# Turning the probabilities of query blocks 6 and 7 by VectorE and DMA in place of TensorE

## The edit

The two heads of blocks 6 and 7 ("far", four units of a pair) are no longer turned by TensorE. ScalarE writes their exponentials in another order of columns, VectorE turns each unit in place in 32x32 squares (one instruction), and SyncE issues 16 DMA for each batch of two units, each moving one group of squares of 32 partitions and both heads (64 KB for block 7, 56 KB for block 6) to its place. The slots of the second half now run from block 7 down to block 4. The second half's product in the next pair moves from slots 3 to 5 to slots 5 to 7 and waits for all 32 transfers; outputs 0 and 1 move ahead of it, and the other fillers move with it. The weights of the last stage are loaded late, into buffers then free, to make room. What is left out of the diff below are the same waits renamed, the moves of ScalarE's and GpSimd's extra work to the new slots, and views of buffers.

```diff
 def block_of(u):
-    return u // 2
+    return u // 2 if u < T else UNITS - 5 - u // 2
+
+
+def far(u):
+    return block_of(u) >= 6
...
 def slot_jobs(g, u):
 
     pair, unit = turned_in(g, u)
-    names = [f"t{unit}_{c}" for c in range(pieces(unit))] if pair >= 0 else []
+    names = [f"t{unit}_{c}" for c in range(pieces(unit))] if pair >= 0 and not far(unit) else []
...
-    names += ["a_0"] * (u == 6 and nxt) + ["b_0"] * (u == 7 and nxt)
+    names += ["a_0"] * (u == 9 and nxt) + ["b_0"] * (u == 10 and nxt)
     if old:
-        names += {8: ["o_0", "o_1"], 9: ["o_2"], 10: ["o_3"], 11: ["o_4"], 13: ["o_5"], 14: ["o_6"], 15: ["o_7"]}.get(u, [])
+        names += {3: ["o_0"], 4: ["o_1"], 8: ["o_2"], 12: ["o_3"], 13: ["o_4"], 14: ["o_5"], 15: ["o_6", "o_7"]}.get(u, [])
     return names
...
-        probs_sb = sb("probs_sb", [P, 4, S])
+        probs_sb = sb("probs_sb", [P, 4, 6 * P])
+        far_sb = sb("far_sb", [P, 4, 4, 8 * 32])
         turned0 = sb("turned0", [P, 2, 4, BANK])
-        turned1 = sb("turned1", [P, 2, 8, BANK])
+        turned1 = sb("turned1", [P, 2, 4, 4, 8 * 32])
...
-        base_w = sb("base_w", [P, KD, D])
-        hr_w = sb("hr_w", [P, KD, HW])
-        up_w = sb("up_w", [P, D])
...
+        def score_pieces(u):
+
+            bank, n, w = 2 * (u % 2), pieces(u), width(u)
+            cuts = [0, BANK, w] if far(u) else [c * w // n for c in range(n + 1)]
+            return [(bank_ps[:, bank + c, 0:hi - lo], slice(lo, hi)) for c, (lo, hi) in enumerate(zip(cuts, cuts[1:]))]
...
+        def far_probs(u):
+            return far_sb[:, u - T, :, 0:32 * (block_of(u) + 1)]
+
+        def far_group(batch, a, b):
+
+            return far_sb[32 * a:32 * a + 32, 2 * batch:2 * batch + 2, b, 0:32 * (8 - batch)]
+
+        def far_home(batch, a, b):
+            return turned1[32 * b:32 * b + 32, :, 3 - batch, a, 0:32 * (8 - batch)]
...
             if i < 4:
                 return turned0[:, h, 0:i + 1, i * P:(i + 1) * P]
             lo, hi = (0, 4) if c == 0 else (4, i + 1)
-            return turned1[:, h, lo:hi, (i - 4) * P:(i - 3) * P]
+            return turned1[:, h, i - 4, :, :].rearrange("p a (j q) -> p j a q", q=32)[:, lo:hi, :, :]
+
+        def laid(o, unit, n):
+
+            if block_of(unit) < 4:
+                return o.rearrange("p (j q) -> p j q", j=n)
+            return o.rearrange("p (j a q) -> p j a q", j=n, q=32)
...
+            def move_far(n, batch):
+
+                sp.wait_ge(far_turned, 4 * n + 2 * batch + 2)
+                if n >= 1:
+                    sp.wait_ge(att_done, 2 * n)
+                for a in range(4):
+                    for b in range(4):
+                        sp.dma_start(far_home(batch, a, b), far_group(batch, a, b)).then_inc(far_moved[batch], 16)
...
+                if g == PAIRS - 1:
+                    n = KD * D
+                    sp.wait_ge(st_rot_lo, 2 * PAIRS)
+                    sp.wait_ge(job_done, done_at(g - 1, "m"))
+                    sp.dma_start(up_w, ffn_w[:, n + KD * HW:]).then_inc(ld_ffn, 16)
+                    sp.dma_start(hr_w, ffn_w[:, n:n + KD * HW].rearrange("p (k n) -> p k n", k=KD)).then_inc(ld_ffn, 16)
                 if g >= 1:
+                    move_far(g - 1, 1)
                     write_inverse(g - 1, 1)
                     read_inverse(g - 1, 1)
...
-                    n = KD * D
-                    sp.dma_start(base_w[:, :, :], ffn_w[:, 0:n].rearrange("p (k n) -> p k n", k=KD)).then_inc(ld_ffn, 16)
-                    sp.dma_start(hr_w[:, :, :], ffn_w[:, n:n + KD * HW].rearrange("p (k n) -> p k n", k=KD)
-                                 ).then_inc(ld_ffn, 16)
-                    sp.dma_start(up_w[:, :], ffn_w[:, n + KD * HW:]).then_inc(ld_ffn, 16)
                     sp.dma_start(bias_sb[:, :], bias.partition_broadcast(P).rearrange("p a s -> p (a s)")).then_inc(ld_ffn, 16)
                     sp.dma_start(rank_sb[:, :, :], rank_tab.rearrange("p (i e) -> p i e", e=NE)).then_inc(ld_ffn, 16)
                 if g + 1 < PAIRS:
                     turn_query(g + 1, 0, 0)
                     turn_query(g + 1, 0, 1)
+                if g == PAIRS - 1:
+                    sp.wait_ge(rope_set, 12 * PAIRS)
+                    sp.dma_start(base_w, ffn_w[:, 0:KD * D].rearrange("p (k n) -> p k n", k=KD)).then_inc(ld_ffn, 16)
                 write_inverse(g, 0)
                 read_inverse(g, 0)
+                move_far(g, 0)
...
+            move_far(PAIRS - 1, 1)
             write_inverse(PAIRS - 1, 1)
             read_inverse(PAIRS - 1, 1)
...
 
                 pe.wait_ge(act_freed, free_at(g, "t15_0"))
                 pe.wait_ge(dve_freed, free_at(g, "t15_1"))
+                for batch in range(2):
+                    pe.wait_ge(far_moved[batch], 16 * UNF * (n + 1))
                 pe.wait_ge(att_scaled, 2 * n + 1)
 
...
                     value_rows(0)
                     value_rows(1)
                 if u == 3 and old:
+                    output(g - 1, 0, g)
+                if u == 4 and old:
+                    output(g - 1, 1, g)
+                if u == 5 and old:
                     start_attend1(g - 1, g)
                     attend(g - 1, 1, 0, 2)
-                if u == 4 and old:
+                if u == 6 and old:
                     attend(g - 1, 1, 2, 4)
-                if u == 5 and old:
+                if u == 7 and old:
                     attend(g - 1, 1, 4, 8)
-                if u == 6 and nxt:
+                if u == 8 and old:
+                    output(g - 1, 2, g)
+                if u == 9 and nxt:
                     query(g + 1, 0, 0, g)
-                if u == 7 and nxt:
+                if u == 10 and nxt:
                     query(g + 1, 0, 1, g)
-                if u == 8 and old:
-                    output(g - 1, 0, g)
-                    output(g - 1, 1, g)
-                if u == 9 and old:
-                    output(g - 1, 2, g)
-                if u == 10 and old:
-                    output(g - 1, 3, g)
-                if u == 11 and old:
-                    output(g - 1, 4, g)
-                if u == 12:
+                if u == 11:
                     start_attend0(g, g)
                     attend(g, 0, 0, 2)
-                if u == 13:
+                if u == 12:
                     attend(g, 0, 2, 4)
+                if u == 12 and old:
+                    output(g - 1, 3, g)
                 if u == 13 and old:
+                    output(g - 1, 4, g)
+                if u == 14 and old:
                     output(g - 1, 5, g)
-                if u == 14 and old:
+                if u == 15 and old:
                     output(g - 1, 6, g)
...
             def exponentials(g, u):
-                if u >= 4:
-                    act.wait_ge(job_done, turned_at(g, u - 4))
+                if far(u):
+                    if g >= 1:
+                        act.wait_ge(far_moved[u // 2 - 4], 16 * UNF * g)
+                elif u >= 4:
+                    act.wait_ge(job_done, turned_at(g, u - 4 if u < T else u - T))
                 elif g >= 1:
                     act.wait_ge(job_done, turned_at(g - 1, u + UNITS - 4))
                 if g >= 1 and u % 8 == 0:
                     act.wait_ge(inverted, 2 * g - 1 + u // 8)
                 act.wait_ge(masked, UNITS * g + u + 1)
-                act.activation(by_piece(probs(u), u), score_ps(u), ACT.Exp, scale=-1.0, bias=low_col[:, u:u + 1],
+                if far(u):
+                    o = far_probs(u).rearrange("p b (j q) -> p j b q", q=32)
+                    scores = score_ps(u).rearrange("p (j b q) -> p j b q", b=4, q=32)
+                else:
+                    o, scores = by_piece(probs(u), u), score_ps(u)
+                act.activation(o, scores, ACT.Exp, scale=-1.0, bias=low_col[:, u:u + 1],
                                accum_out=sum_col[:, u // 8, column(u):column(u) + 1]).then_inc(exped, 1)
...
-                if unit == 8 and pair >= 1:
+                if unit == 12 and pair >= 1:
                     dve.wait_ge(att_done, 2 * pair)
                 o = job(g, f"t{unit}_{c}")
                 n = len(blocks(unit, c))
-                dve.tensor_copy(turned(unit, c), o[:, 0:n * P].rearrange("p (j q) -> p j q", j=n)).then_inc(dve_freed, 1)
+                dve.tensor_copy(turned(unit, c), laid(o[:, 0:n * P], unit, n)).then_inc(dve_freed, 1)
+
+            def turn_far(n, u):
+
+                dve.wait_ge(exped, UNITS * n + u + 1)
+                dve.transpose(far_probs(u), far_probs(u)).then_inc(far_turned, 1)
...
             def extra(g, u):
                 nxt, old = g + 1 < PAIRS, g >= 1
-                if u == 3 and old:
-                    invert(g - 1, 1)
-                if u == 8 and g == 1:
-                    dve.wait_ge(ld_y, UNF)
+                last = g == PAIRS - 1
+                if u in (0, 1) and old:
+                    turn_far(g - 1, u + 10)
+                if u in (11, 12):
+                    turn_far(g, u - 3)
```

(106 more changed lines are left out.)

## The program it belongs to

```python
c_q = hidden_states @ w_q_down                       # 512 -> 192
q_nope, q_rope = (c_q @ w_q_up_nope), rope(c_q @ w_q_up_rope)   # per head: 128 and 64
c_kv, k_rope = hidden_states @ w_kv_down, rope(hidden_states @ w_k_rope)
q_lat = einsum('bhsd,hdr->bhsr', q_nope, wuk)        # 64 per head
scores = (q_lat . c_kv + q_rope . k_rope) / sqrt(192)
probs = softmax(where(causal, scores, min))
out_lat = einsum('bhst,btr->bhsr', probs, c_kv)
out = (out_lat . wuv, all heads side by side) @ w_out
```

## The kernel as it stood

| | before |
|---|---|
| median of three runs | 789.06 us |
| the profiled execution | 787.56 us, its span 785.8 us |
| TensorE matmul, weight load | 751.3 us (96%), 557.6 us (71%) |
| VectorE, ScalarE, GpSimd | 480.2 us (61%), 449.6 us (57%), 396.5 us (50%) |
| mean granted TensorE clock | 0.992 |
| DMA queue of the kernel | 22,528 packets, 47.78 MB, 19.4% of sixteen engines |
| a half swap of the query, 64 KB, issue to landing | 2.0 us (median of 128) |
| TensorE turning, all pairs | 1152 transposes, 169.2 us |
| start of a pair's slot 0; start of the second half's product in slot 3 | 330.49 us; 338.55 us |

### One profiled run, no edit

One profiled execution on the slowest core, in us unless ns is written; L12 is line 12 of the kernel. 1 busy time (PEld: TensorE's weight loads), 2 busy tenths in 40 slices (PEclk: granted clock), 3 DMA queues, 4 the chain that ended last, 5 costly groups with the idle time before them and its releaser, 6 DMA issues.

```text
span 785.8 us, 12506 instructions
## 1 busy us (share of the span) xinstructions
PE 751.3 (96%) x4249; PEld 557.6 (71%) x4249; DVE 480.2 (61%) x1201; ACT 449.6 (57%) x1004; POOL 396.5 (50%) x336
## 2 busy tenths in 40 slices
PE   7869999999999999999999999999999999989696
PEld 3458686868777776868686878778686868675585
DVE  1556474757666565747475666656574757567765
ACT  2447566556566575655656665656565656554433
POOL 1244655646463636465564646363656546450361
PEclk9979999999999999999999999999999999999999
DMA  8323512020120203030201102020203010100002
GB/s 294 90 78 124 180 30 92 25 83 25 34 76 28 87 22 94 15 99 17 88 28 45 59 28 88 28 88 21 95 15 94 21 58 27 40 20 29 1 2 107
DMA packets 22592, 48.59 MB, mean 62 GB/s; under 512 B 4864, under 2 KB 5760, under 8 KB 22272
## 3 DMA queue, kind: packets, MB, share of 16 engines
q1 hardware_dynamic: 22528, 47.78, 19.4%
HBM read 35.83 MB, written 2.23 MB: 48 GB/s over the span
## 4 chain that ended last, share of the span: by engine, by line
PE 90%; DVE 5%; ACT 2%; DMA 1%; issue 1%; SPq 0%; POOL 0%; ACTq 0%; DVEq 0%
PE bank_ps L527 17%; PE bank_ps L518 16%; PE bank_ps L503 10%; PE bank_ps L507 9%; PE bank_ps L505 9%; PE bank_ps L550 4%; PE bank_ps L552 4%; PE bank_ps L551 4%; PE bank_ps L468 2%; PE bank_ps L536 2%; PE bank_ps L484 2%; PE bank_ps L486 2%; PE bank_ps L487 2%; PE bank_ps L485 2%; PE bank_ps L488 2%; PE bank_ps L641 1%
## 5 line engine op out<-in xcount | busy, mean ns | idle before, releaser
L1054 DVE CUSTOM_DVE_ANT_0 bank_ps<-bank_ps,maskrow 128x128 f32<-128x128 f32 (+7 forms) x256 | 195.8, 765 | 196.2 <-PE bank_ps L507 195.9
L805 ACT ACTIVATE probs_sb<-bank_ps,low_col 128x128 f32<-128x128 f32 (+7 forms) x256 | 190.0, 742 | 113.9 <-DVE low_col L1054 109.6
L794 ACT ACTIVATE turned<-bank_ps 128x512 f32<-128x512 f32 (+1 forms) x192 | 104.4, 544 | 147.1 <-PE bank_ps L518 145.0
L518 PE MATMUL bank_ps<-id,probs_sb 128*128 128x128 f32 x1152 | 169.2, 274 | 0.2 <-ACT probs_sb L805 0.2
L518 PEld LDWEIGHTS bank_ps<-id,probs_sb 128*128 128x128 f32 x1152 | 138.7, 141 | 14.2 <-ACT probs_sb L805 0.5
L527 PE MATMUL bank_ps<-turned,values 128*64 128x512 f32 (+3 forms) x768 | 141.1, 496 | 0.0
L954 POOL TENSOR_TENSOR q_lo<-raw,q_hi 128x512 fp32r<-128x512 f32 x62 | 79.8, 1287 | 116.1 <-ACT q_hi L768 113.9
L503 PE MATMUL bank_ps<-key_hi,q_hi 128*128 128x512 f32 (+5 forms) x384 | 118.5, 363 | 9.9 <-DMA key_lo<-key_lo 6.6
L503 PEld LDWEIGHTS bank_ps<-key_hi,q_hi 128*128 128x128 f32 x384 | 70.9, 190 | 61.0 <-ACT probs_sb L805 24.6
L507 PE MATMUL bank_ps<-key_hi,q_lo 128*128 128x512 f32 (+5 forms) x384 | 110.8, 343 | 0.0
L505 PE MATMUL bank_ps<-key_lo,q_hi 128*128 128x512 f32 (+5 forms) x384 | 110.7, 342 | 0.0
(11 more groups left out here) (153 smaller groups left out, 962.0 us busy)
## 6 DMA issues: line engine op xcount, KB each, us to landing
qw_sb<-in_qw SPq DMA_DIRECT2D x16, 576.0 KB, 5.5
ow_sb<-in_ow SPq DMA_DIRECT2D x16, 576.0 KB, 4.7
swp<-raw SPq DMA_DIRECT2D x128, 64.0 KB, 2.0
att<-inv_rows SPq DMA_DIRECT2D x64, 128.0 KB, 2.9
y<-in_x SPq DMA_DIRECT2D x1, 2048.0 KB, 9.2
out<-turned SPq DMA_DIRECT2D x8, 256.0 KB, 2.0
turned<-in_xT SPq DMA_DIRECT2D x4, 256.0 KB, 4.4
cos_sin<-in_tables SPq DMA_DIRECT2D x1, 1024.0 KB, 9.7
```

Source lines behind the costliest of these rows:

```text
L518: mm = pe.transpose(o[:, (j - 4 * c) * P:(j - 4 * c + 1) * P], probs(unit)[:, j * P:(j + 1) * P], id32[:, :])
L794: act.activation(turned(unit, 0), o[:, 0:n * P].rearrange("p (j q) -> p j q", j=n), ACT.Copy).then_inc(act_freed, 1)
L805: act.activation(by_piece(probs(u), u), score_ps(u), ACT.Exp, scale=-1.0, bias=low_col[:, u:u + 1], accum_out=sum_col[:, u // 8, column(u) ...
L1054: dve.tensor_tensor_reduce(out=o, in0=o, in1=by_piece(maskrow[:, S - width(u):], u), scale=-SCALE, scalar=BIG, op0=ALU.add, op1=ALU.min, a ...
```

## On the chip

Change in run time: +17.0%.

The changed kernel took 921.5 us (median of four runs, 919.09 to 929.68) against 789.2 us for the kernel before on the same chip: 1.170 times as long, with an interval of 1.162 to 1.177. The prediction had been 846 us, between 806 and 884.

A forecast was written before the change was run, and what follows sets the result against it. The prediction took TensorE as the limit in steady state: 789 us plus 106 for stalls less 51 for transposes gave 844, and 2 for clock made 846 us, range 806 to 884.

The forecast's parts named there:

- The clock behind the wait: TensorE's granted clock: stalls may cost some clock again, 2 us added in all as the likeliest.
- the one stretch of the kernel before at clock 0.89: Steady state before the change: granted clock 0.89 in the one stretch where TensorE idled for 7.6 of 45 us.
- The stall itself: TensorE at the second half's attention product: stands still about 6.6 us per pair, 106 us in sixteen.
- Sixteen issues: SyncE queue: one transfer takes about 0.57 us to issue, a batch of sixteen about 9.1 us.
- let the second batch begin at 6.3 us into the pair: SyncE queue: batch behind the query's second swap, issued 6.3 us in; last transfer issued at 15.4 us, landing at 17.4.
- TensorE's own arrival: TensorE reaches the second half's attention product after about 10.8 us: 8.1 before, 0.6 less for transposes, 3.3 more for moved work.
- The saving of 51 us for 480 transposes: TensorE: 30 transposes per head pair removed at 0.106 us each, 3.2 us per pair, 51 us over sixteen pairs.
- VectorE and ScalarE did not become the limit: PSUM copies leave ScalarE (57% busy) and VectorE (61%), VectorE gains four square turnings per pair; neither expected to become the limit.

## Looking back

### Why the prediction was wrong

The prediction said that the change makes the kernel slower, because sixteen transfers issued one after another by SyncE end only after TensorE has come to the product that needs them. That is what happened, and it is the main cause. In the measured kernel TensorE stood 126.3 us in sixteen waits for the moved squares. With the same 79.2 MB carried by a quarter as many transfers the waits came to 8.1 us and the kernel took 766.3 us instead of 921.5, against 787.3 us for the kernel before on that chip; that run left out the change of partitions, so it shows the cost and not a kernel that could be used. With half the bytes in the same number of transfers it still took 910.9 us. So it is the number of issues that sets when the last transfer lands, and hardly the bytes: one issue holds SyncE 0.63 us at 32 KB, 0.64 us at 64 KB and 0.68 us at 256 KB. The time was missed by 75 us all the same, and by these terms:

- **The clock behind the wait was the term that failed most.** The prediction gave it 2 us in all; it cost 33.7 us. The trace of the changed kernel has, behind each of the sixteen waits, a granted clock of 0.50 to 0.63 (0.50 is 1.2 GHz) for 3.7 us and of 0.84 to 1.00 for the next 7.1 us. That is a loss of 1.4 to 3.0 us, 2.1 on average. With TensorE kept busy by idle products during the wait the clock stayed at 1.00 behind fourteen of fifteen waits, the product took 1.94 us instead of 3.68, and the kernel took 901.0 us. A round from one such product to the next became 1.5 us shorter and not 2.1, as SyncE's part of it took 0.6 us longer, and the filling held up the second pair by 6.8 us. The prediction had the sign of it in the one stretch of the kernel before at clock 0.89, and put no size to it. The Trainium skill says, in "TensorE: Matmul & The Clock Gate", section "What's actually happening", that a hardware monitor sets TensorE's clock by how busy the engine has been recently, between 1.2 and 2.4 GHz; the trace agrees, with 0.50 behind an idle wait and 1.00 behind a filled one.
- **The stall itself was put at 6.6 us a pair and measured 7.9 on average (126.3 / 16), 20 us too little in all.** Sixteen issues take 10.3 us, not 9.1. And the prediction let the second batch begin at 6.3 us into the pair, right behind the query's swap, while it began at 7.3: the first batch, issued in the late slots of the pair before, reached 4.0 us into the next pair and pushed the swaps back. With the first batch in four transfers the second began at 6.4 us and the wait fell from 8.2 to 7.3 us in that pair, by 0.5 us on average; the kernel took 902.9 us, but only some 5 us of what it gained are that shorter wait. TensorE's own arrival, put at 10.8 us and measured at 11.0, was right.
- **The saving of 51 us for 480 transposes was too large.** With the stall nearly gone a pair kept TensorE busy for 40.1 us against 42.7 before, 2.6 us less and not 3.2 (0.087 us a transpose and not 0.106), 42 us in sixteen pairs. The changed kernel itself agrees: with the mean wait and the mean clock loss a pair would take 42.80 + 8.16 + 2.18 = 53.14 us, and it took 50.43, which is 2.7 us less. With the stall nearly gone small gaps came in, 0.7 us of a pair against 0.1 before, so that a pair was 1.9 us shorter and the whole kernel gained 21 us.
- **One wait was not seen.** The 2 MB load of y is issued behind the first batch, and the change asks for it five slots earlier; TensorE stood for 7.8 us once. Most of this would have been waited anyway, as the wait for the squares right behind it was 3.1 us in place of some 8.

Together, on the spans of the two profiled executions: 785.8 + 126.3 + 33.7 + 7.8 - 42 = 911.6 us, against 917.3 measured. Of the 5.7 us that are left, about 3.5 are a lower granted clock in the first 80 us (0.94 and 0.86 where the kernel before has 1.00 and 0.89); the rest wasn't traced. VectorE and ScalarE did not become the limit, as predicted: VectorE is busy for 55% of the span with 75.0 us of turning in it.

The Trainium skill says, in "DMA: Bandwidth & Descriptors", section "Issuing engines are not separate DMA queues", that the time the sequencer needs to initiate a DMA is usually small relative to the DMA itself. For one transfer here it is a third, 0.64 us against 2.0 us to landing; for sixteen in a row it is the larger part by far, since the landings overlap and the issues add up: 10.3 us against 2.0. "Perfetto Trace Analysis" of the Trainium skill, section "What 'DMA-bound' means", names the other case, a sequencer whose track is solid with DMA issues; this trace agrees for a part of each pair, with 23.8 us of issues without a pause (426.83 to 450.62) in a pair of 50.6 us.

### What to carry to other kernels

Count transfers before bytes: on one queue here each cost 0.63 to 0.68 us of issue at any size from 32 to 256 KB, so a move cut into many small transfers costs its number times that, from the moment its data is ready and the queue is free. Ask what stands behind it in the queue's program order as well, and which transfer was late because of it. When a change puts a wait of several microseconds in front of a busy TensorE, add the stretch at a lower clock behind it, here 1.4 to 3.0 us for waits of about 8 us; and read it behind every wait, since one pair isn't typical. Price removed work by what a whole pair got shorter where a run can show it, and not by the spacing of instructions within one group alone.

### What was not expected of the hardware

- An issue's time hardly depended on the size: 0.63 us from one to the next for 32 partitions and 28 to 32 KB, 0.64 us for 56 to 64 KB, 0.68 us for 128 partitions and 256 KB. Four large transfers landed 2.4 to 2.7 us after their issue, sixteen small ones 2.0 us.
- Now and then a single issue takes 1.2 to 2.0 us in place of 0.6 (438.44 in the timeline above), in the swaps or in the batches alike; the batches of 10.9 to 11.7 us seen in some pairs contain one or more. What causes it was not tried.
- The clock also fell behind waits much shorter than 8 us, though not behind each: with a quarter of the transfers, a wait of 1.6 us (product at 129.46 us) was followed by a granted clock of 0.62 over 3.7 us; with TensorE kept busy, 2.3 us of idling that were left (791.52 us) were followed by 0.56, while 2.7 us (254.11 us) were followed by 1.00.
- VectorE turned 128 x 1024 float32 values in place in 32x32 squares in 1.24 us, and 128 x 896 in 1.10 us, about what its masking pass over as many columns takes (1.23 and 1.10 us).
- Whether the same transfers issued from two queues, or in an order in which batch 1 starts before the swaps, would bring the kernel below the kernel before wasn't tried.
